# Sixteen pairs of attention written out instead of looped, ring slots numbered through, first values between first tiles

### What does this kernel compute?

```python
def fast_sign(x):
    c = jnp.clip(x, -1.3, 1.3)
    return jax.lax.stop_gradient(jnp.sign(x + 1e-06) - c) + c
# x: (32, 64, 56, 56); bin_conv3x3: 3x3 convolution of fast_sign(x) with fast_sign(w), padding 1
residual = x
h = bin_conv3x3(x, w_a, stride=1)
h = batch_norm(h, gamma_a, beta_a)          # over images and pixels
h = bin_conv3x3(h, w_b, stride=1)
h = batch_norm(h, gamma_b, beta_b)
x = residual + h
# attention over the n = 3136 pixels of each image; q, k have 8 channels, v has 64
xf = x.reshape(b, c, n)
q = jnp.einsum('oc,bcn->bon', Wq, xf) + bq[None, :, None]
k = jnp.einsum('oc,bcn->bon', Wk, xf) + bk[None, :, None]
v = jnp.einsum('oc,bcn->bon', Wv, xf) + bv[None, :, None]
att = jax.nn.softmax(jnp.einsum('bcn,bcm->bnm', q, k), axis=-1)
out = jnp.einsum('bcm,bnm->bcn', v, att)
return gamma[0] * out.reshape(x.shape) + x
```

### What does the change do?

All sixteen pairs are written out on every engine, so semaphore counts are constants where they were register values; the helper that put a second instruction behind such waits goes, and so does an offset on one semaphore. The slot in the ring is counted on through all pairs (175 steps of two slots do not come out even with three buffers, and each pair started again at slot 0), so the first steps of a pair wait as all others do. Before pair 0, the value tasks stand behind tiles 2, 6, ..., 26 instead of ahead of tile 0.

```diff
         def at(p, per, c=0):
-            r, n = p
-            return n * per + c if r is None else r * (2 * per) + (n * per + c)
+            return p * per + c
...
+        def score_slot(p, s):
+            return (2 * (STEPS * p + s)) % RING
+
+        def tile_slot(p, s):
+
+            return (2 * (STEPS * p + s) + 1) % RING
+
+        def lead_slot(m):
+
+            return (2 * (m - LEAD) + 1) % RING
...
         def drive(eng, body):
-            body((None, 0), False, True)
-            with eng.Fori(0, (PAIRS - 2) // 2) as it:
-                for u in (1, 2):
-                    body((it, u), True, True)
-            body((None, PAIRS - 1), True, False)
+            for n in range(PAIRS):
+                body(n, n > 0, n < PAIRS - 1)
...
-        def wait_apart(eng, semaphore, value):
-            eng.wait_ge(semaphore, value)
-            if not isinstance(value, int):
-                eng.sem_inc(carrier[eng.engine], 1)
...
             def score(p, s):
...
-                slot = 2 * s % RING
+                slot = score_slot(p, s)
...
-                if s == 0 and is_first(p):
-                    pe.wait_ge(reduced, BASE + LEAD - 2)
-                elif s == 0:
-                    pe.wait_ge(exp_done, at(p, STEPS))
-                elif s == 1:
-                    pe.wait_ge(reduced, at(p, STEPS, BASE + LEAD - 1))
-                elif p[0] is None and p[1] == PAIRS - 1 and s - 2 + LEAD >= STEPS:
+                if p == PAIRS - 1 and s - 2 + LEAD >= STEPS:
                     pe.wait_ge(exp_done, at(p, STEPS, s - 2))
                 else:
-                    pe.wait_ge(reduced, at(p, STEPS, BASE + s - 2 + LEAD + 1))
+                    pe.wait_ge(reduced, at(p, STEPS, s - 2 + LEAD + 1))
...
-                            if s == 0:
-                                pe.wait_ge(reduced, at(p, STEPS, BASE + LEAD))
+                            if s == 0 and is_first(p):
+                                pe.wait_ge(reduced, LEAD)
                             else:
-                                wait_apart(pe, exp_done, at(p, STEPS, s))
-                            tile(q, m, (2 * s + 1) % RING)
+                                pe.wait_ge(exp_done, at(p, STEPS, s))
+                            tile(q, m, tile_slot(p, s))
...
-            for g in range(V_GROUPS):
-                task(first, "v", g, len(GROUPS) + g, misc)
             for m in range(LEAD):
                 if m >= RING:
-                    pe.wait_ge(reduced, BASE + m - RING + 1)
-                tile(first, m, (LEAD - m) % RING)
+                    pe.wait_ge(reduced, m - RING + 1)
+                tile(first, m, lead_slot(m))
+
+                if m % 4 == 2 and m // 4 < V_GROUPS:
+                    task(first, "v", m // 4, len(GROUPS) + m // 4, misc)
```

More of the change, by code:

```diff
@@ L48 @@
 RING = 3
-BASE = 1000
 PE_FIRST = 18
@@ L249, in build @@
         out_done = [sem(f"out_done{i}") for i in range(2)]
-        carrier = {e.engine: sem(f"carrier_{n}")
-                   for n, e in (("sp", nc.sync), ("act", nc.scalar), ("pe", nc.tensor), ("dve", nc.vector))}
         CONSTS = 7
@@ L258, in at @@
         def at(p, per, c=0):
-            r, n = p
-            return n * per + c if r is None else r * (2 * per) + (n * per + c)
+            return p * per + c
         def nxt(p, d):
-            return p[0], p[1] + d
+            return p + d
         def is_first(p):
-            return p[0] is None and p[1] == 0
+            return p == 0
         def row_of(p):
-            r, n = p
-            return n if r is None else r * 2 + n
+            return p
         def parity(p):
-            return p[1] % 2
+            return p % 2
+        def score_slot(p, s):
[4 more added lines that the diff above has]
+            return (2 * (m - LEAD) + 1) % RING
         def acc_of(p, c):
-            return (p[1] + c) % 2
+            return (p + c) % 2
         def drive(eng, body):
-            body((None, 0), False, True)
-            with eng.Fori(0, (PAIRS - 2) // 2) as it:
-                for u in (1, 2):
-                    body((it, u), True, True)
-            body((None, PAIRS - 1), True, False)
+            for n in range(PAIRS):
+                body(n, n > 0, n < PAIRS - 1)
         def steps_of(prep):
             return range(STEPS if prep else STEPS + TAIL)
-        def wait_apart(eng, semaphore, value):
-            eng.wait_ge(semaphore, value)
-            if not isinstance(value, int):
-                eng.sem_inc(carrier[eng.engine], 1)
         def misc_of(p, carry, prep):
@@ L390, in conv_to_sbuf @@
             def conv_to_sbuf(p):
-                wait_apart(sp, x2_ready, at(p, CHUNKS))
+                sp.wait_ge(x2_ready, at(p, CHUNKS))
                 sp.dma_start(conv_in, conv_dram[row_of(p)]).then_inc(conv_back, 16)
@@ L399, in parts_to_dram @@
                                                     (misc_taken, taken)]):
-                    wait_apart(sp, ready, value)
+                    sp.wait_ge(ready, value)
                     dst = parts_dram[lo:hi, :, t].rearrange("c s i n -> (c s) i n")
@@ L404, in parts_from_dram @@
             def parts_from_dram(p):
-                wait_apart(sp, parts_out, at(p, 96, 96))
-                if p[0] is not None or p[1] > 1:
-                    wait_apart(sp, scores_ready, at(nxt(p, -1), STEPS))
+                sp.wait_ge(parts_out, at(p, 96, 96))
+                if p > 1:
+                    sp.wait_ge(scores_ready, at(nxt(p, -1), STEPS))
                 for b in range(2):
@@ L417, in shifts @@
                 first, n = shift_first(c), SHIFT_BLOCKS[c] - shift_first(c)
-                wait_apart(sp, misc_taken, taken)
+                sp.wait_ge(misc_taken, taken)
                 for b in range(2):
@@ L421, in shifts @@
                     sp.dma_start(dst, shift[n * b:n * b + n, :, :]).then_inc(shift_out, 16)
-                wait_apart(sp, shift_out, at(p, 32 * CHUNKS, 32 * (c + 1)))
+                sp.wait_ge(shift_out, at(p, 32 * CHUNKS, 32 * (c + 1)))
                 for b in range(2):
@@ L428, in z_to_dram @@
             def z_to_dram(p, c, taken):
-                wait_apart(sp, misc_taken, taken)
+                sp.wait_ge(misc_taken, taken)
                 if c > 0 or not is_first(p):
-                    wait_apart(sp, z_in, at(p, 16 * CHUNKS, 16 * c))
+                    sp.wait_ge(z_in, at(p, 16 * CHUNKS, 16 * c))
                 sp.dma_start(z_dram, z_raw[0:128:32, :]).then_inc(z_out, 16)
             def z_from_dram(p, c):
-                wait_apart(sp, z_out, at(p, 16 * CHUNKS, 16 * (c + 1)))
+                sp.wait_ge(z_out, at(p, 16 * CHUNKS, 16 * (c + 1)))
                 sp.dma_start(z_in4[:, :, :], z_dram.rearrange("s (p k) -> p s k", k=4)).then_inc(z_in, 16)
             def inverse_to_dram(p, c):
-                wait_apart(sp, inverted, at(p, CHUNKS, c + 1))
+                sp.wait_ge(inverted, at(p, CHUNKS, c + 1))
                 if c > 0 or not is_first(p):
-                    wait_apart(sp, inv_in, at(p, 32 * CHUNKS, 32 * c))
+                    sp.wait_ge(inv_in, at(p, 32 * CHUNKS, 32 * c))
                 sp.dma_start(inv_dram.rearrange("b (p k) -> p b k", k=4), z_sum[:, :, :]).then_inc(inv_out, 16)
             def inverse_from_dram(p, c):
-                wait_apart(sp, inv_out, at(p, 16 * CHUNKS, 16 * (c + 1)))
+                sp.wait_ge(inv_out, at(p, 16 * CHUNKS, 16 * (c + 1)))
                 if c > 0 or not is_first(p):
-                    wait_apart(sp, scaled, at(p, CHUNKS, c))
+                    sp.wait_ge(scaled, at(p, CHUNKS, c))
                 for b in range(2):
@@ L453, in store @@
                 sl = slice(c * CW, (c + 1) * CW)
-                wait_apart(sp, chunk_done, at(p, CHUNKS, c + 1))
+                sp.wait_ge(chunk_done, at(p, CHUNKS, c + 1))
                 sp.dma_start(out[row_of(p), :, sl], xbuf[:, s, sl]).then_inc(out_done[s], 16)
@@ L459, in load @@
                 sl = slice(c * CW, (c + 1) * CW)
-                r, n = p
-                k = 16 * CHUNKS
-                wait_apart(sp, out_done[s], (n // 2) * k + 16 * (c + 1) if r is None else r * k + ((n // 2) * k + 16 * (c + 1)))
+                sp.wait_ge(out_done[s], 16 * CHUNKS * (p // 2) + 16 * (c + 1))
                 sp.dma_start(xbuf[:, s, sl], x[row_of(nxt(p, 2)), :, sl]).then_inc(x_in[s], 16)
@@ L471, in body @@
                         q, c = at_load
-                        if not (p[0] is None and q[1] + 2 >= PAIRS):
+                        if q + 2 < PAIRS:
                             load(q, c)
-                    if prep and s == X2_STEPS[-1] + 2 and not (p[0] is None and p[1] + 2 >= PAIRS):
+                    if prep and s == X2_STEPS[-1] + 2 and p + 2 < PAIRS:
                         conv_to_sbuf(nxt(p, 2))
@@ L493, in _ @@
             for g in range(len(GROUPS)):
-                parts_to_dram((None, 0), g, g + 1)
+                parts_to_dram(0, g, g + 1)
             sp.wait_ge(padded, 4)
```

(58 more changed lines are left out.)

### What did one profiled run look like?

How to read it: one execution, slowest core, us unless ns; L and a number is a source line. 1 busy time by engine, 2 the same in 40 slices (tenths; PEclk the granted TensorE clock), 3 DMA queues, 4 the chain that set the end, 5 groups by cost and what they waited for, 6 DMA issues and landing times.

```text
span 4870.2 us, 99174 instructions
## 1 busy us (share of the span) xinstructions
PE 4738.3 (97%) x29928; PEld 1485.2 (30%) x29928; DVE 3500.1 (72%) x4081; ACT 2998.9 (62%) x3553; POOL 4031.3 (83%) x1922
## 2 busy tenths in 40 slices
PE   7878999999999999999999999999999999999999
PEld 5551223232232323223232323223232322323222
DVE  3559777777777777777777777777777777777772
ACT  8864666666666656666566656666566665666665
POOL 0005998999889888998889889998889998898997
PEclk9987999999999999999999999999999999999999
DMA  9650101010110101010110101011010101101000
GB/s 267 179 151 16 31 19 41 19 41 19 31 29 22 39 21 40 20 42 21 28 32 19 41 20 41 19 31 29 20 41 19 41 21 35 25 22 27 13 13 17
DMA packets 182517, 194.68 MB, mean 40 GB/s; under 512 B 96224, under 2 KB 171328, under 8 KB 179648
## 3 DMA queue, kind: packets, MB, share of 16 engines
q1 hardware_dynamic: 181952, 187.78, 15.5%
HBM read 110.64 MB, written 49.99 MB: 33 GB/s over the span
## 4 chain that ended last, share of the span: by engine, by line
PE 91%; ACT 4%; DMA 2%; DVE 2%; issue 1%; POOL 0%; SPq 0%; POOLq 0%; DVEq 0%; ACTq 0%
PE bank L670 51%; PE ring L656 17%; PE ring L633 11%; PE bank L623 7%; PE bank L605 2%; DMA xbuf<-in_x 2%; DVE maxes L952 1%; ACT qk L737 1%; ACT values L737 1%; ACT sums L737 1%; PE ring L566 1%; PE bank L611 1%; ACT big L743 1%; PE bank L597 1%; POOL sums L547 0%
## 5 line engine op out<-in xcount | busy, mean ns | idle before, releaser
L547 POOL TENSOR_TENSOR sums<-sums,big 128x896 f32<-128x896 f32 x1792 | 3782.0, 2110 | 288.2 <-POOL sums L547 220.0
L952 DVE TENSOR_REDUCE maxes<-ring 128x2 f32<-128x896 f32 x2800 | 3037.6, 1090 | 1112.7 <-PE ring L633 1097.2
L828 ACT ACTIVATE big<-ring 128x896 f32<-128x896 f32 (+1 forms) x2800 | 2567.5, 917 | 1722.5 <-PE ring L656 1652.0
L670 PE MATMUL bank<-big,values 128*64 128x448 f32 x11200 | 2727.5, 566 | 0.0
L656 PE MATMUL ring<-qk 51*128 51x448 bf16 x5600 | 1022.4, 362 | 20.8 <-issue 18.3
L633 PE MATMUL ring<-qk 48*128 48x448 bf16 x5600 | 1009.2, 357 | 21.8 <-DVE maxes L952 19.5
L656 PEld LDWEIGHTS ring<-qk 51*128 51x128 bf16 x5600 | 268.6, 93 | 1887.3 <-issue 1617.5
L670 PEld LDWEIGHTS bank<-big,values 128*64 128x64 f32 x11200 | 556.2, 135 | 793.2 <-issue 793.0
L547 POOL TENSOR_TENSOR sums<-big 128x896 f32<-128x896 f32 x112 | 233.4, 2084 | 210.3 <-ACT big L828 206.7
L633 PEld LDWEIGHTS ring<-qk 48*128 48x128 bf16 x5600 | 331.7, 93 | 109.3 <-DVE maxes L952 42.1
L623 PE MATMUL bank<-big,ones 128*32 128x448 f32 x3136 | 361.0, 544 | 0.0
(11 more groups left out here) (82 smaller groups left out, 1160.5 us busy)
## 6 DMA issues: line engine op xcount, KB each, us to landing
xbuf<-in_x SPq DMA_DIRECT2D x18, 1568.0 KB, 11.4
big<-inverse_rows SPq DMA_DIRECT2D x224, 112.0 KB, 2.9
out<-xbuf SPq DMA_DIRECT2D x112, 224.0 KB, 2.0
xbuf<-in_x SPq DMA_DIRECT2D x98, 224.0 KB, 2.5
conv_rows<-big SPq DMA_DIRECT2D x16, 784.0 KB, 5.6
big<-conv_rows SPq DMA_DIRECT2D x15, 784.0 KB, 5.3
qk<-part_rows SPq DMA_DIRECT2D x96, 98.0 KB
sums<-sums SPq DMA_DIRECT2D x22, 413.2 KB, 4.1
```

What stands on the lines that cost most here:

```text
L547: nc.gpsimd.tensor_tensor(acc, sl[0] if n == 0 else acc, sl[-1], ALU.add).then_inc(pool_added, 1)
L670: m = nc.tensor.matmul(pv[CH * b:CH * b + CH, 0:CW], v[parity(p)][:, j, CH * b:CH * b + CH], probs[:, j, b, :], start=(j == 0), stop=(j == ...
L828: nc.scalar.activation(slot(j, rows), ring[2 * s % RING][0:rows, :, 0:CW], ACT.Exp).then_inc(exp_done, 1)
L952: nc.vector.tensor_reduce(maxes[0:rows, :, j, c], ring[slot][0:rows, :, 0:CW], AX, ALU.max).then_inc(reduced, 1)
```

### How long did it take before?

| | before |
|---|---|
| time, median of 3 | 4878.48 us |
| profiled execution | 4872.55 us |
| its span | 4870.2 us |
| TensorE (PE) busy | 4738.3 us, 97% |
| GpSimd (POOL) busy | 4031.3 us, 83% |
| VectorE (DVE) busy | 3500.1 us, 72% |
| ScalarE (ACT) busy | 2998.9 us, 62% |
| share of PE in the chain that ended last | 91% |
| granted clock, mean | 0.983 |

### Faster or slower?

Run time went down by 0.85%.

The changed kernel takes 4835.58 us (median of 4 runs, 4832.65 to 4836.15), the kernel before beside it 4876.40 us (4 runs, 4871.59 to 4882.26): 40.8 us less, ratio 0.9915, 95% interval 0.9897 to 0.9932. The profiled execution took 4835.66 us.

A forecast was written before the change was run, and what follows sets the result against it. The prediction took TensorE to bound the kernel from the first scores to the last. Back edges 26, ring 2.5 and start 3 made 31.5 us off 4878.5, so 4847 us, range 4834 to 4860.

The forecast's parts named there:

- TensorE bounds the kernel, a step is 1.39 us in looped and in straight code: First scores to last: TensorE works almost without a gap, at 1.39 us a step in the written-out first pair and looped ones.
- The six back edges: At the loop's jumps back: TensorE waits and slow steps lose 4.37 us each, six times, 26 us gained by writing out.
- The dropped second instructions: Wait helpers and register arithmetic in the steps: off the path, as VectorE, ScalarE and GpSimd have slack; no gain counted.
- The ring numbered through: At the other pair boundaries: the ring's restart makes a step about 0.3 us longer; some nine of them give 2.5 us.
- The values between the tiles: At the start: tiles begin 6.8 us sooner, less 3.6 us of idle from value tasks between them; net gain 3 us.
- The way to the other side: At fifteen boundaries and within bodies: instruction waits of about 3 us, ten more than now, give 4885 us; chance of slower 0.02.

### Why was the prediction right in its direction, and 9 us short?

Forecast were 4847 us in a range of 4834 to 4860, a gain of 31.5 us; measured were 4835.58 us and a gain of 40.8. The main cause of the gain is the loop's six back edges, the jumps from the end of its body to its start: each stops TensorE, the engine that bounds the kernel, for about 3 us and leaves it at half clock behind that, 31.9 us for the six. It is the cause that was named, and its size was too small; one part was called free and is not, and one gain never came. These misses pull the sum in opposite ways. It is in part luck that the time still lies in the range, 1.6 us from its end.

**TensorE bounds the kernel, a step is 1.39 us in looped and in straight code.** Right. After the change, thirteen of the fourteen middle pairs take 275.78 us and the other 276.13 us, and the median step is 1.389 us on both sides.

**The six back edges, priced at 4.37 us each, 26 us.** Right as a mechanism, and the main cause of the outcome: around the six edges the kernel before spends 31.9 us more than the changed one. The price was taken from the first edge, which is among the cheapest; the six cost 4.5 to 6.3 us, 5.3 on average. In each, the record of TensorE's branch lasts 3.6 to 4.3 us, against 0.08 us where the loop ends, and then the granted clock is 0.50, 1.2 GHz, for 3.4 or 6.8 us, in which the value products of a step take up to 1.76 us for 0.97. With a loop of four pairs in its body and two back edges instead of six the kernel took 4855.3 us, 18.6 us less than before, and with only the loop written out 4839.4, 34.5 us less; that alone is most of the gain.

The Trainium skill, page "Runtime: NRT & Kernel Launch", section "Instruction fetch mechanics", says that a taken branch breaks the sequential prefetch of instructions and may have to wait for a transfer of the target's page. The trace agrees in part: in TensorE's instruction queue a packet of 16 KB starts 0.9 to 1.2 us into each of the six taken branches and none near the one that is not taken. That packet ends 1.3 to 1.7 us before the branch does, and what fills the rest is not shown.

**The dropped second instructions (the semaphore increment behind each wait for a register value) and the register arithmetic are off the path.** This step failed for the increments. It was argued from the slack of the other engines and from the usual step of 1.39 us, which hides a few late steps in a pair. With the loop kept and the increments gone from TensorE, VectorE and ScalarE, the kernel took 4863.7 us, 8.2 us less (ratio 0.9985, 0.9975 to 0.9995), and the 6.6 us of late steps inside the pairs went. The register arithmetic was still there, so inside the pairs it cost nothing that can be seen. In that trace the edges were 3.6 us cheaper too, but half clock lasted 3.4 us behind all six, where it lasts 6.8 us behind three of them in the kernel before; whether the increments did that is open.

**The ring numbered through, 2.5 us.** The sum came out, the division behind it did not. It was taken as about 0.3 us at some nine boundaries. With the restart kept in straight code, a boundary costs 0.17 us, at all fifteen of them, 2.5 us in all; in the looped kernel a boundary without a back edge costs 0.28 to 0.36 us, so about half of that was not the ring's. Between the medians of two kernels with and without the restart, 4839.4 and 4837.8 us, the difference can't be told from noise.

**The values between the tiles, 3 us.** Failed, on the estimate that the transfer of queries and keys lands 2 to 3 us after its last issue. It lands about 9 us after: in the changed kernel the first tile starts at 364.85 us and waited for it, where the last issue ended at 355.69 us. The value tasks had been hidden behind this transfer all along: before, its last landing is at 363.87 us and the first tile starts at 364.29. With the value tasks put back ahead of the tiles, the kernel took 4837.8 us, within the noise of the changed one. What the start lost, 2.3 us to the first exponential and 1.0 us in pair 0, is not all from the move: 0.6 us are there before the first tile, and with only the loop written out and the start's order kept, the first exponential comes 1.9 us later than before as well. In pair 0 the full clock came back 26.3 us behind the first exponential, and 25.1 us before the change; with the value tasks put back it was 24.3 us, and pair 0 2.1 us shorter than in the changed kernel.

The sum by the traces: 31.9 (the back edges, the ring's restart there included) + 6.6 (late steps inside the pairs) + 2.5 (the other boundaries) = 41.0 us in pairs 1 to 14, less 3.3 us at the start and 1.3 us at the end, 36.4 us between the spans. The medians are 40.8 us apart; the profiled execution of the kernel before lies 3.9 us under its median.

**The way to the other side, engines that wait for instructions in long straight code, 4885 us.** Its arithmetic does not hold: ten waits of 3 us cancel the gain and give about 4878 us, not 4885. It did not come about in the changed kernel, in which TensorE waits 0.2 us in all from 700 to 4500 us. But it was no idle thought: with one more semaphore increment behind the waits of TensorE alone, straight code took 4888.2 us, more than the looped kernel. Writing out and dropping these instructions belong together.

### What carries over to other kernels?

Where one engine is busy to 97% and waits for "issue" at a regular distance, look for the loop's back edge: count the stall and the slower matmuls behind it, at every edge and not at the first alone. Longer bodies buy a good part of it (two edges for six gave 18.6 of the 40.8 us); writing out buys the rest, if the bounding engine's queue also gets leaner. Before moving work out of a wait, ask what else ends at the same time: here a transfer landed just when the moved work was done.

### What did the runs show of the hardware that was not expected?

- TensorE in straight code can stop between matmuls where no wait is written when its queue holds a little more. With 236 instruction packets of 16 KB for its queue the middle pairs are even to within 0.4 us (one late step, of 0.57 us, which in two other straight kernels without the increments stands at the same place). With 246 (a semaphore increment behind its waits), 30 steps late by 0.45 us or more, 38 us together, show up in pairs 1 to 14, 25 of them at the same steps in a second kernel, which has the increments on all engines. That the queue runs out of instructions there is the likely reading, as the trace puts 17.0 us of the stops on no wait and 19 of the 30 steps have such a packet starting in the step or up to 2.5 us before it. It is not shown.
- These packets take 0.9 to 1.6 us where a stop follows, as the others do. Ten of the 18 beside a stop overlap a data transfer and eight do not; in the changed kernel 78 of 188 overlap one, and it has a single late step of 0.57 us. So it is not the data transfers that make the difference.
- Why the looped kernel before, with 277 such packets, has no such stops inside its bodies, is open. Its increments and register operations are in TensorE's queue as well, and yet its late steps there are about 0.3 us, nearly all at the same steps of every body.
- A taken branch holds every engine's instructions, though the records look different. On TensorE the branch itself lasts 3.6 to 4.3 us. On VectorE, ScalarE, GpSimd and SyncE its record is 0.04 to 0.06 us, and the next instruction of the sequencer starts 2.5 to 4.4 us behind it. Only TensorE has no slack to hide that. The Trainium skill, page "Advanced Engine Details and Errata", section "Control Flow Timing", gives about 108 ns for a compare-and-branch; the 76 ns of TensorE's branch that was not taken are of that order, the taken ones on TensorE are not.
- After a stall of about 3 us in an otherwise unbroken stream, the granted clock fell to 0.50 for 3.4 us at three edges and 6.8 us at the other three. The two steps behind the edge are 0.8 us longer in the second kind, more than half of the 1.4 us between edges of 4.5 to 4.8 and 5.7 to 6.3 us.
